# Field-pair interactions of a recommendation tower: pairs inside a stage carried by full blocks, ScalarE's row sums cut into quarters

## The chip, the core and the metric

One core of one Trainium2 chip runs the kernel. The metric is device time in microseconds (us) of one execution; lower is better. The engines are TensorE (PE, with PEld for its weight loads), VectorE (DVE), ScalarE (ACT), GpSimd (POOL) and SyncE (SP, which here only issues DMAs).

## What is computed

A batch of 512 samples looks up 32 embedding rows of 64 values, one from each table. For each of the 496 pairs of fields (i, j) a scalar is formed from the two embeddings and a 64 x 64 matrix of that pair, and a small three-layer network follows:

```python
e  = stack([tbl_f[ids[:, f]] for f in range(32)])            # 512 x 32 x 64
kp = einsum('bpe,fpe,bpf->bp', e[:, row], kernel, e[:, col])  # 496 pairs, row < col
h  = concatenate([kp, dense_ctx], axis=1)                     # 512 x 512
h  = maximum(h @ W_top1 + b_top1, 0)
h  = maximum(h @ W_top2 + b_top2, 0)
y  = h @ W_top3
```

All arithmetic is fp32.

## The kernel before

**Stages.** The 32 fields are laid out as 16 stages of two fields. Stage J's factor is a 128 x 512 tile: 64 embedding rows of field 2J in partitions 0 to 63, those of field 2J+1 in partitions 64 to 127, samples along the columns. Stages 0 to 2 ("hot") are made from small tables by one-hot matmuls (L566, until 28.7 us). The others are looked up by GpSimd, eight indirect DMAs a stage, and turned on TensorE by four transposes (a "turn", L577) into the one PSUM tile t_ps, from which ScalarE copies the factor (L475). The next turn waits for that copy.

**Blocks.** A block (m, J) with m < J does the four pairs between two stages: two matmuls of 64 x 128 weights (L604 on array rows 0 to 63, L605 on rows 64 to 127), each recorded as two passes, into the two banks of one of three u_ps buffers. VectorE multiplies the result by factor m (L540) into prod. A round of four strips of prod, two blocks, is summed over partitions by four 128 x 32 matmuls (L626, a "sum", eight records) into z_ps. In 32 of the 120 blocks ("batch blocks", L598) the operands change places; VectorE writes the product (L523) into a ring of XP = 4 slots, and ScalarE sums the rows of one block with 16 ACTIVATE instructions that accumulate (L483).

**Pairs inside a stage.** The 16 pairs (2m, 2m+1) are done by eight single blocks (m, m), each for two stages: two 64 x 64 matmuls (L601 on rows 64 to 127 and columns 0 to 63, L602 on rows 0 to 63 and columns 64 to 127), two half-height products (L535, L536), and one strip.

**Order.** `plan()` writes the order of turns, blocks and sums out ahead, from constants: when a lookup lands, what a block, a sum and a turn cost. PE follows `steps`, ACT follows `act_steps`, in which turn copies and row sums are mixed; DVE follows the blocks and three bank copies (z_sb, L516). A single block (m, m) needs stage m+1; all others need stage J. The step "batch" comes after the last block and waits for all row sums; the last sums and the network follow. A block n on PE waits for the product of block n - 3. SP loads the pair matrices in 12 chunks, each after a block two chunks back has gone.

In what follows the *half shape* is 64 x 128 (L604, L605, L598), the *quarter shape* 64 x 64 (L601, L602), and a sum's shape 128 x 32, a turn's 128 x 128.

Of the kernel before, what the change touches and what calls it, by code (L numbers as in the profile page):

```python
# [11 lines left out]
P = 128  # L12
# [3 lines left out]
STRIPS = 4  # L16
# [3 lines left out]
XP = 4  # L20
# [12 lines left out]
LOOKUP_US, LANDS_US, FIRST_LOOKUP_US = 5.0, 3.5, 9.5  # L33
# [7 lines left out]


# [29 lines left out]
def blocks():  # L72

    out = []
    for J in range(NJ):
        if J % 4 == 3:
            out += [(J - 3, J - 3), (J - 1, J - 1)]
# [5 lines left out]
        out += [(m, J) for m in (others[end:] if units else others)]  # L85
    return out


def single(block):
    return block[0] == block[1]  # L90


def quad_of(block):

    m, J = block
    q = m - (m - FIRST_QUAD) % 2
    return (q - FIRST_QUAD) // 2 if not single(block) and q in BATCH_UNITS.get(J, ()) else None
# [7 lines left out]
def block_width(block):  # L105
    return E if single(block) else P


def strips_of(block):

    m, J = block
    if single(block):
        return [((2 * m, 2 * m + 1), (2 * m + 2, 2 * m + 3))]
    return [((2 * m, j), (2 * m + 1, j)) for j in (2 * J, 2 * J + 1)]


def rounds():


    out, strip = [], STRIPS  # L120
    for n, block in enumerate(blocks()):
        if quad_of(block) is not None:
            continue
        if strip == STRIPS:
            out.append([])
            strip = 0
        out[-1].append((n, strip))
        strip += len(strips_of(block))
        assert strip <= STRIPS
    return out  # L130
# [16 lines left out]
def z_rows():  # L147

    order = field_order()
    row = np.full((NBANK, P), -1, np.int64)  # L150
    for g, parts in enumerate(rounds()):
        k, r = bank_of(g)
        for n, first in parts:
            for s, halves in enumerate(strips_of(blocks()[n])):
                for h, (i, j) in enumerate(halves):
                    row[k, 32 * (first + s) + 2 * r + h] = pair_index(*sorted((order[i], order[j])))
# [23 lines left out]
def columns():  # L180

    return [0] + list(np.cumsum([block_width(b) for b in blocks()]))


def needs(block):

    return block[1] + 1 if single(block) else block[1]


def plan():  # L190
# [8 lines left out]
    ends = {parts[-1][0]: g for g, parts in enumerate(all_rounds)}  # L199
# [3 lines left out]
    turned, product, act_steps, queue, reduced = {}, {}, [], [], []  # L203
    todo, pending, fresh, burst = list(range(NJ)), [], [], 0

    def reduce(until, count):

        nonlocal act
# [14 lines left out]
    def add_sum():  # L223
        nonlocal pe, dve
        g = pending.pop(0)
        steps.append(("sum", g))
        pe = max(pe, product[all_rounds[g][-1][0]]) + SUM_US
# [6 lines left out]
    for n in range(len(block)):  # L234
        while needs(block[n]) not in turned:
            while len(pending) > 1 and max(pe, product[all_rounds[pending[0]][-1][0]]) + SUM_US <= landed[todo[0]]:
                add_sum()
            turn()
            if needs(block[n]) in turned and pending and product[all_rounds[pending[0]][-1][0]] <= pe:
                add_sum()  # L240
        steps.append(("block", n))
        pe = max(pe, turned[needs(block[n])], product.get(n - NU, 0)) + BLOCK_US
# [31 lines left out]
def build(nc, ids, tables, kern, dense, w1, b1, w2, b2, w3, sel, ident_d, hot_ids_d, hot_rows_d, out):  # L274
# [3 lines left out]
    block, at = blocks(), columns()  # L278
# [10 lines left out]
    with ctx:  # L289
# [10 lines left out]
        k_sb = sb("k_sb", [P, at[-1]])  # L300
# [37 lines left out]
        hot_rows_in = sem("hot_rows_in")  # L338
        t_in = [sem(f"t_in{i}") for i in range(2 * len(HOT_STAGES))]
# [20 lines left out]

        def chunk_of(n):
            return next(c for c in range(chunks) if n < edges[c + 1])

        def round_of(n):

            return next((g, s) for g, parts in enumerate(all_rounds) for i, s in parts if i == n)
# [44 lines left out]
        def _(sp):  # L411
# [4 lines left out]
            def load_chunk(c):  # L416
                a, z = at[edges[c]], at[edges[c + 1]]
                sp.dma_start(k_sb[:, a:z], kern[:, a:z]).then_inc(k_in[c], 16)
# [10 lines left out]
            for c in range(EARLY_CHUNKS, chunks):  # L429
                sp.wait_ge(u_ready, edges[c - CHUNKS_AHEAD])  # L430
                load_chunk(c)
            sp.dma_start(w1_sb[:, :, :], w1).then_inc(weights_in, 16)
# [26 lines left out]
        def _(act):  # L459
# [12 lines left out]
            for what, n in act_steps:  # L472
# [3 lines left out]
                elif what == "reduce":  # L476
                    act.wait_ge(prod_ready, batch_blocks[n] + 1)
                    for h in range(2):
                        for t in range(2):
                            for i in range(4):  # L480
                                one = batch_prod[:, n % XP, h, (4 * t + i) * E:(4 * t + i + 1) * E]
                                z = batch_row(n // 2, h, i)
                                last = act.activation(one, one, ACT.Copy, accum_out=batch_z[:, 2 * (n % 2) + t, z:z + 1])  # L483
                    last.then_inc(reduced, 1)
# [14 lines left out]
        def _(dve):  # L499
# [12 lines left out]
            for what, n in steps:  # L512
# [13 lines left out]
                elif what == "block":  # L526
# [5 lines left out]
                    u = u_ps[n % NU]  # L532
                    if single(block[n]):
                        dve.wait_ge(x_ready, rank[m + 1] + 1)
                        dve.tensor_tensor(prod[0:E, g % TS, s, :], u[0:E, 0, :], factor[0:E, m, :], ALU.mult)  # L535
                        dve.tensor_tensor(prod[E:P, g % TS, s, :], u[E:P, 1, :], factor[E:P, m + 1, :],  # L536
                                          ALU.mult).then_inc(prod_ready, 1)
                    else:
                        dve.wait_ge(x_ready, rank[m] + 1)
                        dve.tensor_tensor(prod[:, g % TS, s:s + 2, :], u[:, :, :],  # L540
                                          factor[:, m:m + 1, :].to_broadcast([P, 2, B]),
                                          ALU.mult).then_inc(prod_ready, 1)

        @block_ctx.tensor
        def _(pe):
            pe.wait_ge(zeros_ready, 1)
            loaded = 0
            for what, n in steps:
# [30 lines left out]
                elif what == "block":  # L579
# [5 lines left out]
                    pe.wait_ge(x_ready, rank[needs(block[n])] + 1)  # L585
# [4 lines left out]
                    k = k_sb[:, at[n]:at[n + 1]]  # L590
                    if n in batch_blocks:
                        half = batch_blocks.index(n) % 2
                        k = k_sb[:, at[n - half]:at[n - half + 2]]
# [19 lines left out]
                elif what == "sum":  # L613
# [8 lines left out]
                    pe.wait_ge(prod_ready, all_rounds[n][-1][0] + 1)  # L622
# [84 lines left out]
```

## Time and profile before

| | us |
|---|---|
| median of three runs (231.85 to 232.16) | 232.1 |
| the profiled execution, device time | 231.93 |
| its span, first to last instruction | 230.0 |
| PE busy | 220.8 (96%) |
| DVE busy | 171.8 (75%) |
| ACT busy | 137.4 (60%) |
| POOL busy | 101.2 (44%) |

Starts of instructions are measured; a matmul's end is modelled (one pass is shown with 0.59 us although the next of the same shape starts 0.43 us later), so the text reads PE by the distance between starts. "[1.99 <-ACT factor L475]" behind a row is the idle time of the engine before it and what ended it; "issue" names nothing.

### The profile page before, as it was taken

The page shows a single profiled execution, that of the slowest core. Times are in us where ns is not written, and L with a number is a line of the kernel's source. Part 1 is how long each engine was busy: PE and PEld are TensorE (multiplying, and loading weights), DVE is VectorE, ACT ScalarE, POOL GpSimd, SP SyncE. Part 2 cuts the span into 40 slices and gives each one's busy share as a digit, 9 for nine tenths or more (in the row PEclk, how much of TensorE's full clock was granted, in tenths as well). Part 3 has the DMA queues.
Part 4 walks back from the last instruction along what each step waited for, and adds up shares of the span by engine and source line. Part 5 has one row for each costly group of instructions (what it writes and reads, how often), then busy time and mean ns, then how long its engine had stood idle before and what let it go on. Part 6 is the DMA issues. An engine that isn't in the chain of part 4 may idle for free.

```text
span 230.0 us, 4178 instructions
## 1 busy us (share of the span) xinstructions
PE 220.8 (96%) x1244; PEld 89.7 (39%) x1244; DVE 171.8 (75%) x188; ACT 137.4 (60%) x1049; POOL 101.2 (44%) x108
## 2 busy tenths in 40 slices
PE   7999989899979699999999999998999999999995
PEld 2333333234243335544254444542453333333441
DVE  0899778874959589799899879889988989830100
ACT  0031021101948595999999989999999997010222
POOL 4788777777777777777777740000000000000000
PEclk9999999999999999999999999999999999999999
DMA  6795124421141151151231510300910000000000
GB/s 178 211 297 217 23 51 138 122 70 23 35 154 26 29 157 27 31 161 31 51 139 30 162 25 0 128 1 0 342 34 0 1 3 0 0 3 0 0 0 0
DMA packets 8201, 16.68 MB, mean 73 GB/s; under 512 B 2930, under 2 KB 3318, under 8 KB 8052
## 3 DMA queue, kind: packets, MB, share of 16 engines
q1 hardware_dynamic: 3496, 11.38, 14.9%
q0 software_dynamic: 3328, 3.41, 7.6%
q10 hardware_dynamic: 1356, 1.64, 2.6%
q8 instruction: 10, 0.16, 0.3%
q14 instruction: 11, 0.09, 0.1%
HBM read 16.42 MB, written 0.00 MB: 71 GB/s over the span
## 4 chain that ended last, share of the span: by engine, by line
PE 82%; ACT 13%; DVE 2%; issue 2%; DVEq 0%
PE u_ps L604 27%; PE z_ps L626 16%; ACT early L483 12%; PE u_ps L598 10%; PE u_ps L566 9%; PE u_ps L601 3%; PE u_ps L406 3%; PE t_ps L551 3%; PE t_ps L577 3%; PE u_ps L638 2%; PE t_ps L406 1%; PE u_ps L632 1%; ACT factor L475 1%; PE u_ps L642 1%; PE u_ps L605 1%
## 5 line engine op out<-in xcount | busy, mean ns | idle before, releaser
L483 ACT ACTIVATE early<-early 128x64 f32<-128x64 f32 x512 | 122.3, 246 | 11.6 <-DVE early L523 11.6
L540 DVE TENSOR_TENSOR prod<-u_ps,factor 128x1024 f32<-128x1024 f32 x88 | 102.7, 1217 | 13.3 <-PE u_ps L605 12.9
L483 ACT ACTIVATION_READ_ACCUMULATOR early<-early 128x1 f32 x512 | 98.4, 192 | 0.0
L604 PE MATMUL u_ps<-factor,k_sb 64*128 64x512 f32 x176 | 84.5, 604 | 1.3 <-issue 0.7
L605 PE MATMUL u_ps<-factor,k_sb 64*128 64x512 f32 x176 | 84.7, 605 | 0.0
L453 POOL DMA_INDIRECT gathered<-in_tbl,ids_sb x72 | 67.9, 943 | 21.9 <-issue 21.9
L604 PEld LDWEIGHTS u_ps<-factor,k_sb 64*128 64x128 f32 x176 | 30.1, 186 | 45.5 <-issue 42.5
L626 PE MATMUL z_ps<-prod,sel_sb 128*32 128x512 f32 x368 | 46.5, 601 | 0.0
L523 DVE TENSOR_TENSOR early<-u_ps,quads 128x1024 f32<-128x1024 f32 x32 | 38.0, 1219 | 8.6 <-PE u_ps L598 7.7
L453 POOL DMA_INDIRECT quads<-in_tbl,ids_sb x32 | 33.1, 1035 | 12.0 <-issue 9.4
L598 PE MATMUL u_ps<-k_sb,factor 64*128 64x256 f32 x256 | 31.5, 384 | 2.0 <-ACT factor L475 2.0
L598 PEld LDWEIGHTS u_ps<-k_sb,factor 64*128 64x128 f32 x256 | 23.9, 187 | 15.1 <-issue 8.4
L605 PEld LDWEIGHTS u_ps<-factor,k_sb 64*128 64x128 f32 x176 | 29.6, 186 | 0.0
L510 DVE TENSOR_SCALAR h_sb<-early,hot_rows 128x512 f32<-128x512 int32 x48 | 20.2, 491 | 5.8 <-DMA early<-in_hot_ids 5.8
L475 ACT COPY factor<-t_ps 128x512 f32<-128x512 f32 x13 | 7.4, 569 | 23.8 <-PE t_ps L577 23.8
L566 PE MATMUL u_ps<-h_sb,early 125*64 125x512 f32 x96 | 20.8, 593 | 0.0
L626 PEld LDWEIGHTS z_ps<-prod,sel_sb 128*32 128x32 f32 x368 | 8.5, 108 | 26.5 <-DVE prod L540 10.0
L566 PEld LDWEIGHTS u_ps<-h_sb,early 125*64 125x64 f32 x96 | 6.8, 136 | 13.5 <-issue 6.8
L475 ACT COPY factor<-u_ps 128x512 f32<-128x512 f32 x3 | 1.8, 586 | 13.9 <-PE u_ps L566 13.9
L516 DVE COPY z_sb<-z_ps 128x512 f32<-128x512 f32 x3 | 2.0, 683 | 10.2 <-PE z_ps L626 10.2
L601 PE MATMUL u_ps<-factor,k_sb 64*64 64x512 f32 x16 | 8.5, 611 | 1.2 <-issue 1.2
L491 ACT ACTIVATE h_sb<-t_ps,b_sb 128x512 f32<-128x512 f32 x1 | 0.7, 687 | 14.7 <-PE t_ps L632 14.7
(37 smaller groups left out, 85.1 us busy)
## 6 DMA issues: line engine op xcount, KB each, us to landing
k_sb<-in_kern SPq DMA_DIRECT2D x4, 768.0 KB, 4.3
k_sb<-in_kern SPq DMA_DIRECT2D x4, 736.0 KB, 4.3
early<-in_hot_ids SPq DMA_DIRECT2D x6, 256.0 KB, 5.0
early<-in_tbl ACTq DMA_DIRECT2D x6, 224.0 KB
gathered<-in_tbl,ids_sb POOLq DMA_INDIRECT x72, 2.5
w_sb<-in_w SPq DMA_DIRECT2D x1, 1024.0 KB, 5.9
k_sb<-in_kern SPq DMA_DIRECT2D x1, 704.0 KB, 3.9
quads<-in_tbl,ids_sb POOLq DMA_INDIRECT x32
```

The lines of the kernel that those rows point to most:

```text
L453: pool.indirect_dma_start(lookup_sb(J, t)[:, h * E:(h + 1) * E], None, tables[f], bass.IndirectOffsetOnAxis(ap=ids_sb[:, t, f:f + 1], axis=0),
L475: act.copy(factor[:, n, :], turn_ps(n)).then_inc(x_ready, 1)
L483: last = act.activation(one, one, ACT.Copy, accum_out=batch_z[:, 2 * (n % 2) + t, z:z + 1])
L510: dve.tensor_scalar(hot[:, pair % RING, h, :], hot_ids[:, 2 * i + h, :], hot_rows[:, c:c + 1], None, ALU.is_equal).then_inc(hot_ready, 1)
L523: dve.tensor_tensor(batch_prod[:, w % XP, :, :], u_ps[n % NU][:, :, :], by.rearrange("p q t c -> p q (t c)").to_broadcast([P, 2, B]), ALU. ...
L540: dve.tensor_tensor(prod[:, g % TS, s:s + 2, :], u[:, :, :], factor[:, m:m + 1, :].to_broadcast([P, 2, B]), ALU.mult).then_inc(prod_ready, 1)
L566: last = pe.matmul(to[h * E:(h + 1) * E, :], t_raw[:, 2 * i + h, c, :], hot[0:HOT_ROWS, pair % RING, h, :], start=c == 0, stop=c == HOT_CH ...
L598: last = pe.matmul(u[:, h, 4 * E * t:4 * E * (t + 1)], factor[rows, J, b:b + P], k[rows, :], start=True, stop=True)
L601: pe.matmul(u[0:E, 0, :], k[E:P, :], factor[E:P, m, :], start=True, stop=True)
L604: pe.matmul(u[:, 0, :], k[0:E, :], factor[0:E, J, :], start=True, stop=True)
L605: last = pe.matmul(u[:, 1, :], k[E:P, :], factor[E:P, J, :], start=True, stop=True)
L626: last = pe.matmul(z_ps[32 * c:32 * c + 32, :], sel_sb[:, 30 - 2 * r:62 - 2 * r], prod[:, n % TS, c, :], start=r == 0, stop=last_of_bank(n))
```

## The change

- The eight single blocks go. For eight of the 120 blocks, (1,2), (3,4), ... (13,14) and (0,15), called NEXT, the pair (2m, 2J+1) is replaced by the pair (2m, 2m+1). Such a block has one matmul of the half shape on rows 0 to 63 and two of the quarter shape on rows 64 to 127, one for each half of the columns.
- The 8 pairs pushed out, and the 8 pairs inside the stages J of the NEXT blocks, go into four *rest* blocks, listed as (J, J) for J = 4, 8, 12 and 15: four quarter-shape matmuls, one for each quarter of the array, and one full product. Two of the four need a factor in the other half of the partitions; SP brings it by two DMAs (`swap_fields`) from `factor` into a new tile `swapped`.
- There are 124 blocks where there were 128, and still 46 sums.
- The row sums of a batch block are planned in quarters of four ACTIVATEs, so that a turn copy can stand between quarters. The ring for batch products has XP = 6 slots.
- Two constants of the plan change (a lookup lands 2.7 us after its issue, not 3.5; the first lookup starts at 5.6, not 9.5), and with them where turns stand. The new order begins: turns 0 to 2, (0,1), (0,2), (1,2), turn 3, (0,3), turn 4, (1,3), (2,3), (0,4), (1,4), two sums, turn 5.

```diff
-XP = 4
+XP = 6
-LOOKUP_US, LANDS_US, FIRST_LOOKUP_US = 5.0, 3.5, 9.5
+LOOKUP_US, LANDS_US, FIRST_LOOKUP_US = 5.0, 2.7, 5.6
+NEXT = [(m, m + 1) for m in range(1, NJ - 1, 2)] + [(0, NJ - 1)]
+RESTS = {b[1]: (a, b) for a, b in zip(NEXT[::2], NEXT[1::2])}
...
 def strips_of(block):
     m, J = block
-    if single(block):
-        return [((2 * m, 2 * m + 1), (2 * m + 2, 2 * m + 3))]
-    return [((2 * m, j), (2 * m + 1, j)) for j in (2 * J, 2 * J + 1)]
+    if is_rest(block):
+        return [((2 * b, 2 * b + 1), (2 * b + 1, 2 * a)) for a, b in RESTS[J]]
+    out = [[(2 * m, j), (2 * m + 1, j)] for j in (2 * J, 2 * J + 1)]
+    if block in NEXT:
+        out[1][0] = (2 * m, 2 * m + 1)
+    return out
...
         while queue and (max(act, queue[0]) < until or len(reduced) < count):
-            act = max(act, queue.pop(0)) + REDUCE_US
-            act_steps.append(("reduce", len(reduced)))
-            reduced.append(act)
+            act = max(act, queue[0]) + REDUCE_US / 4
+            act_steps.append(("reduce", (len(reduced), quarter)))
+            quarter = (quarter + 1) % 4
+            if not quarter:
+                queue.pop(0)
+                reduced.append(act)
...
+            def swap_fields(i):
+                a, b = RESTS[block[rests[i]][1]][0]
+                sp.wait_ge(x_ready, rank[b] + 1)
+                if i:
+                    sp.wait_ge(u_ready, rests[i - 1] + 1)
+                sp.dma_start(swapped[0:E, :], factor[E:P, b, :]).then_inc(swapped_in, 16)
+                sp.dma_start(swapped[E:P, :], factor[0:E, a, :]).then_inc(swapped_in, 16)
...
             for c in range(EARLY_CHUNKS, chunks):
+                for i, n in enumerate(rests):
+                    if edges[c - 1 - CHUNKS_AHEAD] <= first_with(block[n][1]) < edges[c - CHUNKS_AHEAD]:
+                        swap_fields(i)
                 sp.wait_ge(u_ready, edges[c - CHUNKS_AHEAD])
                 load_chunk(c)
...
-                    elif single(block[n]):
-                        pe.matmul(u[0:E, 0, :], k[E:P, :], factor[E:P, m, :], start=True, stop=True)
-                        last = pe.matmul(u[E:P, 1, :], k[0:E, :], factor[0:E, m + 1, :], start=True, stop=True)
+                    elif is_rest(block[n]):
+                        pe.wait_ge(swapped_in, 2 * 16 * (rests.index(n) + 1))
+                        a, b = RESTS[J][1]
+                        pe.matmul(u[0:E, 0, :], k[0:E, 0:E], swapped[0:E, :], start=True, stop=True)
+                        pe.matmul(u[E:P, 0, :], k[E:P, E:P], swapped[E:P, :], start=True, stop=True)
+                        pe.matmul(u[0:E, 1, :], k[E:P, 0:E], factor[E:P, b, :], start=True, stop=True)
+                        last = pe.matmul(u[E:P, 1, :], k[0:E, E:P], factor[0:E, a, :], start=True, stop=True)
+                    elif block[n] in NEXT:
+                        pe.matmul(u[:, 0, :], k[0:E, :], factor[0:E, J, :], start=True, stop=True)
+                        pe.matmul(u[0:E, 1, :], k[E:P, 0:E], factor[E:P, m, :], start=True, stop=True)
+                        last = pe.matmul(u[E:P, 1, :], k[E:P, E:P], factor[E:P, J, :], start=True, stop=True)
                     else:
                         pe.matmul(u[:, 0, :], k[0:E, :], factor[0:E, J, :], start=True, stop=True)
                         last = pe.matmul(u[:, 1, :], k[E:P, :], factor[E:P, J, :], start=True, stop=True)
```

## Rows read from the trace of the kernel before

**Rows 1.** Windows: stretch, length, busy us of each engine, granted clock, DMA share, GB/s

```profile
28.71:201.08 172.37, 167.23 (x1031) 70.00 (x1029) 148.53 (x137) 129.97 (x1038) 80.85 (x86) 1.00 0.23 66
```

**Rows 2.** Timeline, PE and PEld, 30.5 to 32.6 us: start, duration, engine, line

```profile
30.54 0.59 PE L604 MATMUL u_ps<-factor,k_sb 64*128 64x512 f32 x1
30.54 0.19 PEld L604 LDWEIGHTS u_ps<-factor,k_sb 64*128 64x128 f32 x1 [0.23 <-issue]
30.96 0.59 PE L604 MATMUL u_ps<-factor,k_sb 64*128 64x512 f32 x1
...
31.49 0.13 PEld L601 LDWEIGHTS u_ps<-factor,k_sb 64*64 64x64 f32 x1 [0.76 <-issue]
31.49 0.64 PE L601 MATMUL u_ps<-factor,k_sb 64*64 64x512 f32 x1
...
31.97 0.59 PE L601 MATMUL u_ps<-factor,k_sb 64*64 64x512 f32 x1
```

**Rows 3.** Timeline, PE: turns and sums, and the block behind each

```profile
44.68 0.66 PE L577 MATMUL t_ps<-ident,quads 128*128 128x128 f32 x4
46.06 0.67 PE L604 MATMUL u_ps<-factor,k_sb 64*128 64x512 f32 x1 [0.72 <-issue]
...
62.13 0.64 PE L626 MATMUL z_ps<-prod,sel_sb 128*32 128x512 f32 x4
...
63.13 0.66 PE L577 MATMUL t_ps<-ident,gathered 128*128 128x128 f32 x4
63.72 1.07 PE L626 MATMUL z_ps<-prod,sel_sb 128*32 128x512 f32 x8
65.94 0.61 PE L601 MATMUL u_ps<-factor,k_sb 64*64 64x512 f32 x1 [1.15 <-issue]
...
74.95 1.06 PE L626 MATMUL z_ps<-prod,sel_sb 128*32 128x512 f32 x8
78.00 0.92 PE L598 MATMUL u_ps<-k_sb,factor 64*128 64x256 f32 x6 [1.99 <-ACT factor L475]
```

**Rows 4.** Chain that ended last, 56 to 80 us: start, length, what

```profile
69.73 7.75 ACT early L483 x64
77.48 0.48 ACT factor L475
```

**Rows 5.** Timeline, PE: first passes of blocks that started late

```profile
57.87 0.59 PE L604 MATMUL u_ps<-factor,k_sb 64*128 64x512 f32 x1
...
58.87 0.66 PE L604 MATMUL u_ps<-factor,k_sb 64*128 64x512 f32 x1
...
60.00 0.67 PE L604 MATMUL u_ps<-factor,k_sb 64*128 64x512 f32 x1
...
61.13 0.61 PE L601 MATMUL u_ps<-factor,k_sb 64*64 64x512 f32 x1
...
126.36 0.59 PE L604 MATMUL u_ps<-factor,k_sb 64*128 64x512 f32 x1
...
126.99 0.66 PE L604 MATMUL u_ps<-factor,k_sb 64*128 64x512 f32 x1
...
157.54 0.60 PE L604 MATMUL u_ps<-factor,k_sb 64*128 64x512 f32 x1
...
159.20 0.67 PE L604 MATMUL u_ps<-factor,k_sb 64*128 64x512 f32 x1 [0.60 <-DVE prod L540]
```

**Rows 6.** Timeline, DVE: products merged (x is their count)

```profile
70.74 5.77 DVE L540 TENSOR_TENSOR prod<-u_ps,factor 128x1024 f32<-128x1024 f32 x5
...
156.10 1.22 DVE L523 TENSOR_TENSOR early<-u_ps,quads 128x1024 f32<-128x1024 f32 x1 [0.36 <-ACT early L483]
```

**Rows 7.** Timeline, ACT: the copy behind the last row sum

```profile
201.77 0.59 ACT L487 COPY z_sb<-t_ps 128x512 f32<-128x512 f32 x1 [7.58 <-PE t_ps L611]
```

**Rows 8.** Line L453, lookups: ns min/median/max, first and last start; landing

```profile
L453 POOL DMA_INDIRECT gathered<-in_tbl,ids_sb x72: 940/944/947, 45.9 to 134.5; - x72
...
DMA to landing us min/median/max: 2.4/2.5/4.1
```

More of the change, by code:

```diff
@@ L84, in blocks, with is_rest @@
             out += [(q, J), (q + 1, J)] + [(m, J) for m in others[first:end]]
-        out += [(m, J) for m in (others[end:] if units else others)]
+        out += [(m, J) for m in (others[end:] if units else others)] + [(J, J)] * (J in RESTS)
     return out
-def single(block):
+def is_rest(block):
     return block[0] == block[1]
@@ L96, in quad_of, with contracted @@
     q = m - (m - FIRST_QUAD) % 2
-    return (q - FIRST_QUAD) // 2 if not single(block) and q in BATCH_UNITS.get(J, ()) else None
+    return (q - FIRST_QUAD) // 2 if not is_rest(block) and q in BATCH_UNITS.get(J, ()) else None
 def batch_units():
     return [n for n, b in enumerate(blocks()) if quad_of(b) is not None and (b[0] - FIRST_QUAD) % 2 == 0]
-def block_width(block):
-    return E if single(block) else P
 def strips_of(block):
     m, J = block
-    if single(block):
-        return [((2 * m, 2 * m + 1), (2 * m + 2, 2 * m + 3))]
-    return [((2 * m, j), (2 * m + 1, j)) for j in (2 * J, 2 * J + 1)]
-def rounds():
[L120 to L130, printed above, removed]
+    if is_rest(block):
[4 more added lines that the diff above has]
+    return out
+def contracted(block):
+    return ((0, 1), (1, 0)) if is_rest(block) else ((0, 0), (1, 1))
+def rounds():
+    left = [n for n, block in enumerate(blocks()) if quad_of(block) is None]
+    return [left[i:i + 2] for i in range(0, len(left), 2)]
 def bank_of(g):
@@ L152, in z_rows @@
         k, r = bank_of(g)
-        for n, first in parts:
+        for c, n in enumerate(parts):
             for s, halves in enumerate(strips_of(blocks()[n])):
                 for h, (i, j) in enumerate(halves):
-                    row[k, 32 * (first + s) + 2 * r + h] = pair_index(*sorted((order[i], order[j])))
+                    row[k, 32 * (2 * c + s) + 2 * r + h] = pair_index(*sorted((order[i], order[j])))
     for u, n in enumerate(batch_units()):
@@ L177, in chunk_edges @@
     return edges
[L180 to L187, printed above, removed]
 def plan():
@@ L226, in add_sum @@
         steps.append(("sum", g))
-        pe = max(pe, product[all_rounds[g][-1][0]]) + SUM_US
+        pe = max(pe, product[all_rounds[g][-1]]) + SUM_US
         if last_of_bank(g):
@@ L234, in plan @@
     for n in range(len(block)):
-        while needs(block[n]) not in turned:
-            while len(pending) > 1 and max(pe, product[all_rounds[pending[0]][-1][0]]) + SUM_US <= landed[todo[0]]:
+        while block[n][1] not in turned:
+            while len(pending) > 1 and max(pe, product[all_rounds[pending[0]][-1]]) + SUM_US <= landed[todo[0]]:
                 add_sum()
             turn()
-            if needs(block[n]) in turned and pending and product[all_rounds[pending[0]][-1][0]] <= pe:
+            if block[n][1] in turned and pending and product[all_rounds[pending[0]][-1]] <= pe:
                 add_sum()
         steps.append(("block", n))
-        pe = max(pe, turned[needs(block[n])], product.get(n - NU, 0)) + BLOCK_US
+        pe = max(pe, turned[block[n][1]], product.get(n - NU, 0)) + BLOCK_US
         batch = quad_of(block[n]) is not None
@@ L276, in build @@
     ALU, ACT = mybir.AluOpType, mybir.ActivationFunctionType
-    block, at = blocks(), columns()
+    block = blocks()
     edges = chunk_edges()
@@ L299, in build @@
         factor = sb("factor", [P, NJ, B])
-        k_sb = sb("k_sb", [P, at[-1]])
+        k_sb = sb("k_sb", [P, len(block), P])
+        swapped = sb("swapped", [P, B])
         w1_sb = sb("w1_sb", [P, NBANK, H1])
@@ L359, in build, with first_with @@
         y_out = sem("y_out")
+        rests = [n for n, b in enumerate(block) if is_rest(b)]
+        def first_with(J):
+            return next(n for n, b in enumerate(block) if b[1] == J)
         def chunk_of(n):
@@ L364, in round_of @@
         def round_of(n):
-            return next((g, s) for g, parts in enumerate(all_rounds) for i, s in parts if i == n)
+            return next((g, 2 * parts.index(n)) for g, parts in enumerate(all_rounds) if n in parts)
         ring_stages = [J for J in dma_stages() if not FIRST_QUAD <= J < FIRST_QUAD + 2 * NQ]
@@ L429, in _ @@
             for c in range(EARLY_CHUNKS, chunks):
+                for i, n in enumerate(rests):
+                    if edges[c - 1 - CHUNKS_AHEAD] <= first_with(block[n][1]) < edges[c - CHUNKS_AHEAD]:
+                        swap_fields(i)
                 sp.wait_ge(u_ready, edges[c - CHUNKS_AHEAD])
                 load_chunk(c)
+            for i, n in enumerate(rests):
+                if first_with(block[n][1]) >= edges[chunks - 1 - CHUNKS_AHEAD]:
+                    swap_fields(i)
             sp.dma_start(w1_sb[:, :, :], w1).then_inc(weights_in, 16)
@@ L476, in _ @@
                 elif what == "reduce":
[L477 to L484, printed above, removed]
+                    w, quarter = n
+                    h, t = divmod(quarter, 2)
+                    if quarter == 0:
+                        act.wait_ge(prod_ready, batch_blocks[w] + 1)
+                    for i in range(4):
+                        one = batch_prod[:, w % XP, h, (4 * t + i) * E:(4 * t + i + 1) * E]
+                        z = batch_row(w // 2, h, i)
+                        last = act.activation(one, one, ACT.Copy, accum_out=batch_z[:, 2 * (w % 2) + t, z:z + 1])
+                    if quarter == 3:
+                        last.then_inc(reduced, 1)
                 elif what == "batch":
@@ L584, in _ @@
                         loaded += 1
-                    pe.wait_ge(x_ready, rank[needs(block[n])] + 1)
+                    pe.wait_ge(x_ready, rank[block[n][1]] + 1)
                     if n >= NU:
@@ L589, in _ @@
                         pe.wait_ge(x_ready, n + 1)
-                    k = k_sb[:, at[n]:at[n + 1]]
+                    k = k_sb[:, n, :]
                     if n in batch_blocks:
                         half = batch_blocks.index(n) % 2
-                        k = k_sb[:, at[n - half]:at[n - half + 2]]
+                        k = k_sb[:, n - half:n - half + 2, :].rearrange("p n c -> p (n c)")
                         for t in range(2):
@@ L664, in oriented @@
         return one if fi < fj else one.T
-    at = columns()
-    kt = np.empty((P, at[-1]), np.float32)
-    for n, (m, J) in enumerate(blocks()):
-        k = kt[:, at[n]:at[n + 1]]
-        if m == J:
-            k[E:] = oriented(2 * m, 2 * m + 1)
-            k[:E] = oriented(2 * m + 3, 2 * m + 2)
-        else:
-            for h in range(2):
-                for i in range(2):
-                    k[h * E:(h + 1) * E, i * E:(i + 1) * E] = oriented(2 * m + i, 2 * J + h)
+    kt = np.empty((P, len(blocks()), P), np.float32)
+    for n, block in enumerate(blocks()):
+        for halves, rows in zip(strips_of(block), contracted(block)):
+            for i, (pair, h) in enumerate(zip(halves, rows)):
+                kt[h * E:(h + 1) * E, n, i * E:(i + 1) * E] = oriented(*pair)
     sel = np.zeros((P, 62), np.float32)
```

31 lines of the change are left out of this document (14 added, 17 removed).

## The prediction

> **What bounds the kernel now.** I read the busy shares first, then the windows by stage, then PE's timeline pass by pass. The table above has PE at 96%. The change touches only the stretch between the hot stages and the last sums: 172.37 us in which PE is shown busy for 167.23 at the full granted clock of 1.00, DVE for 148.53 and ACT for 129.97 [rows 1]. So PE's stream of passes sets the length, and the questions are what a slot of this stream costs and where it stops.
>
> *A slot.* Passes of one shape follow each other every 0.42 to 0.43 us, and the next weights load beside the running pass (the load at 30.54, for the pass at 30.96) [rows 2]. The half-shape pass has its twin L605 on the other rows at the same time; a block is two such steps, 0.86. Where the shape changes, from L604 to L601, the distance is 31.49 - 30.96 = 0.53, 0.10 more, and the weight load starts only with the new pass, at 31.49: nothing of the new shape is begun while the old one runs. The second L601 pass then comes after 0.48, 0.05 more, which I read as the load that was not covered [rows 2]. A sum is 1.00 with its change (62.13 to 63.13), a turn 0.59 (63.13 to 63.72) [rows 3].
>
> *Stops.* From the distances between starts, each less the slot it should have: turn 5 to the block that needs it 1.38 - 0.59 = 0.79; the sum at 63.72 takes 2.22, a stop of 1.22; the one at 74.95 takes 3.05, a stop of 2.05 [rows 3]. The last is explained by the chain: ACT sums rows for 7.75 us without a break, 69.73 to 77.48, copies turn 8 only then, and PE goes on at 78.00 [rows 3, 4]; the one before it is of the same make. Blocks at 57.87, 58.87 and 60.00 take 1.00, 1.13 and 1.13 where 0.86, 0.86 and 0.96 were due, 0.58 in all: a long run of blocks meets DVE's pace, five products in 5.77, or 1.14 apart [rows 5, 6]. At 126.99 a second pass is followed after 0.63, 0.20 too late, and 157.54 to 159.20 is 1.66 instead of 0.86, 0.80 too late [rows 5]; there DVE had waited 0.36 for ACT's row sums, because the batch ring was full [rows 6]. Sum of these: 0.79 + 1.22 + 2.05 + 0.58 + 0.20 + 0.80 = 5.64. Stops of 0.1 are left out. One more, behind turn 3, stays: block (0,3) stands right behind it and waits for its copy as turn 4 does now.
>
> **The change, part by part.**
>
> *Eight singles out, four rests in.* Every block is 0.86 of stream on PE: 4 x 0.86 = 3.4 less. A rest has four quarter matmuls; that all four run at once no row shows, only that two quarters on opposite corners do (L601 and L602, a single block's two). Bounds: 0.86 each if all run, 1.72 if by twos, so 0 to 3.4 in total; I take 0, since four matmuls on separate columns of the array run together in a sum, eight passes in 1.00 [rows 3]. DVE saves too (two products become one), beside PE's stream, for nothing.
>
> *Shape changes of the new order.* Counting neighbours of unlike shape in the two step lists between turn 3 and the last block, the NEXT blocks taken as half shape: 84 now, 82 after. 2 x 0.10 = 0.2 less.
>
> *The NEXT blocks.* This is the term that decides. The half-shape matmul uses rows 0 to 63, the quarters rows 64 to 127, so they touch no common part of the array. If they ran side by side, as L604 and L605 do, a NEXT block would cost 0.86, nothing extra. If the rule of [rows 2] holds here also, the quarters begin only after the half is through: 0.10 for the change, 0.05 for the load, 0.86 for the quarters, 1.01 more. In the list two NEXT blocks ((9,10) and (0,15)) have half-shape blocks behind them in the same run, which need a further change and load, some 0.2 each (the load of twice the columns estimated at twice 0.05); two are followed by a rest, which saves a change and a load of 0.15 each. 8 x 1.01 + 0.4 - 0.3 = 8.2. Bounds 0 and 8.2. I take 8.2: the row is of the same two shapes, and what it shows is a load that does not run ahead across a change of shape, while loads within one shape always do. No row shows two shapes on separate rows, so this stays open. In the Trainium skill, TensorEngine Tiling (Array Packing), Key Properties, says that changing the tiling mode, not just the tile, drains TensorE; by that rule the term is 8.2, without it 0. The 0.10 at the change agrees with it.
>
> *Row sums in quarters, ring of six.* The instructions are the same 512. Turn 7's copy now stands after six quarters instead of eight, turn 8's after seven. For turn 7: PE reaches it one NEXT block and its change later, so ACT is there first and the 1.22 goes. For turn 8: one quarter is 7.75 / 8 = 0.97, so at most 2.05 - 0.97 = 1.08 stays; PE gets there later by the next item's 0.4, and DVE delivers the product sooner without a single's two products ahead of it; I take 0.3, bounds 0 and 1.1. With six slots the full ring goes and with it the 0.20 and 0.36 of the 0.80; the bank copy in the same place stays, 0.4. ACT's own end: now it has 7.58 to spare behind its last row sum [rows 7], and its work is not longer, so the batch step doesn't wait.
>
> *Turns earlier.* Turn 5 no longer stands right ahead of a block of its stage: 0.79 goes. The run of seven blocks becomes one of six, (3,7) to (5,7): 0.4 of the 0.58 stays. Could PE reach a turn ahead of its lookup? The 72 lookups of the ring, stages 7 to 15, run from 45.9 to 134.5, so 10 us a stage, and land 2.5 after issue [rows 8]: stage 7 by 58, stage 8 by 68. Turn 7 comes at 63.13 now [rows 3], 5 behind. A stage of eight blocks, two sums and a turn is 8 x 0.86 + 2 x 1.00 + 0.59 = 9.5 without its changes, and later stages are longer than the 10 us between landings, so the margin stays until the stop ahead of turn 8 is gone and grows from stage 9 on. Saved by turn 8 are at most 0.79 + 1.22 + 1.7. Nothing, then, but within 1 to 2 us of something.
>
> *The swaps.* Eight DMAs on SP behind a chunk load that has been released, with a wait that is long fulfilled, and ahead of a wait that comes at least four blocks later: nothing queued behind them is late. Their data is asked for some blocks ahead of each rest. Cost 0; if a landing took as long as the slowest lookup, 4.1 [rows 8], it would still be inside the six blocks, 6 x 0.86 = 5.2, between the block that releases the first swap and the first rest.
>
> *Sum.* -3.4 - 0.2 + 8.2 - (5.64 - 0.3 - 0.4 - 0.4 = 4.5) = +0.1. The profiled execution is 231.93 with a span of 230.0, 0.2 under the median of 232.1; so 232.0 and 232.2, and I give 232.1. The tail behind the last block is unchanged.
>
> **The rivals.**
>
> *Side by side (chance 0.27).* The quarters of NEXT run beside the half: -3.4 - 0.2 - 4.5 = -8.1, 224.0. For it: separate rows; the two halves of a block run like this now, though they stand in the program one behind the other. Against it: [rows 2]. The Trainium skill's TensorE: Matmul & The Clock Gate, Part 3, The mechanism, would have weight loads run beside running matmuls wherever the row group differs, which is this rival. ACT would then end nearer to PE, by some 4 us, still ahead.
>
> *The two quarters of NEXT one after the other (0.07).* They share rows 64 to 127 and differ in columns. If matmuls that share rows can't run together in this shape, 8 x 0.86 = 6.9 more, 239. It decides from 0.1 a block on (0.8 in all). Against it: the four strips of a sum share all rows and run together [rows 3].
>
> *The copies don't get through (0.05).* The quarters are planned by estimates; if ACT is behind its plan, turn 8's copy waits as now and turn 7's as well: 1.22 + 1.7 more, 235.0. That would be the change not doing what it says. Against it: the release at 77.48 follows the order on ACT directly.
>
> **How the numbers follow.** Forecast 0.61, the three rivals 0.39. The forecast's own range is 231.2 to 233.2: stops kept from 0 to 2.2 instead of 1.1, and the stops of 0.1. With 0.27 for the first rival the range must reach it: 223.5 to 233.2; left out are the two dear rivals, 0.12. Some 0.2%, 0.46 us, is what a measurement can tell from no change. Of the forecast's 0.61, 0.17 lie below 231.6, 0.32 within, 0.12 above. Faster 0.27 + 0.17 = 0.44, same 0.32, slower 0.12 + 0.12 = 0.24.
>
> **What would show it.** In a NEXT block of the changed kernel: whether the quarters' first pass starts beside the half's first (side by side) or some 0.96 after it (0.86 + 0.10). In a rest: four passes within 0.03. Before block (3,8): PE's stop behind turn 8, 0.3. DVE: no idle ended by ACT. The forecast is wrong if quarters start beside halves; if it holds, PE's passes are some 8 us longer and its stops 4.5 shorter.

## The result, and the profile after

The changed kernel takes 233.63 us (median of 20 runs, 233.25 to 234.09); the kernel before, run beside it, 232.16 (20 runs). The ratio is 1.0043, with a 95% interval of 1.0023 to 1.0063: slower by 0.4%, where no change was forecast. The kernel before has runs near 232.2 at a mean granted clock of 1.00 and others near 234 at 0.993; the ratios in this text mix the two, against the first kind alone they are 0.2 to 0.4% higher, and where less counts the text goes by the traces.

The profiled execution took 233.59 with a span of 231.8 (before: 231.93 and 230.0), 0.7% more. Its page, part 1, busy us of each engine:

```profile
PE 224.0 (97%) x1260; PEld 91.2 (39%) x1260; DVE 166.0 (72%) x176; ACT 138.1 (60%) x1049; POOL 102.0 (44%) x108
```

Its windows, the stretch from the first block to the batch step, which answers to [rows 1] (same columns):

```profile
28.65:202.85 174.20, 171.32 (x1046) 70.64 (x1044) 142.98 (x125) 130.66 (x1038) 81.33 (x87) 1.00 0.24 71
```

The stretch is 174.20 long where it was 172.37: all of the loss, 1.8, lies here, at the same clock of 1.00. The tail behind it is 28.95 against 28.92. DVE's work fell by 5.55, and nothing came of it.

The timeline of the changed kernel at one NEXT block, PE and PEld (start, duration, engine, line); a turn stands behind it. It answers to [rows 2]:

```profile
60.97 1.02 PE L623 MATMUL u_ps<-factor,k_sb 64*128 64x512 f32 x2
...
61.92 0.13 PEld L624 LDWEIGHTS u_ps<-factor,k_sb 64*64 64x64 f32 x1 [0.76 <-issue]
61.92 0.64 PE L624 MATMUL u_ps<-factor,k_sb 64*64 64x512 f32 x1
...
61.92 0.64 PE L625 MATMUL u_ps<-factor,k_sb 64*64 64x512 f32 x1
...
62.40 0.59 PE L624 MATMUL u_ps<-factor,k_sb 64*64 64x512 f32 x1
...
62.92 0.33 PE L592 MATMUL t_ps<-ident,gathered 128*128 128x128 f32 x1
```

The two passes of the half shape (L623, rows 0 to 63) go first; the quarters (L624, L625, rows 64 to 127) load and start 0.95 later, both at once. The block takes 62.92 - 60.97 = 1.95 where an ordinary one takes 0.86.

A rest block, the same view: four quarters within 0.02, twice, and the next block 1.02 behind the first pass.

```profile
145.01 0.64 PE L618 MATMUL u_ps<-swapped,k_sb 64*64 64x512 f32 x1
145.02 0.64 PE L619 MATMUL u_ps<-swapped,k_sb 64*64 64x512 f32 x1
145.03 0.64 PE L620 MATMUL u_ps<-factor,k_sb 64*64 64x512 f32 x1
145.03 0.64 PE L621 MATMUL u_ps<-factor,k_sb 64*64 64x512 f32 x1
...
146.03 1.78 PE L613 MATMUL u_ps<-k_sb,factor 64*128 64x256 f32 x14
```

Turn 8 and its sum, which answer to 74.95 and 78.00 of [rows 3]: the next block comes 74.26 - 73.02 = 1.24 after the sum's start, a stop of 0.24 where it was 2.05.

```profile
73.02 1.07 PE L649 MATMUL z_ps<-prod,sel_sb 128*32 128x512 f32 x8
74.26 2.00 PE L613 MATMUL u_ps<-k_sb,factor 64*128 64x256 f32 x16 [0.17 <-ACT factor L490]
```

And two stops that the kernel before does not have in these places. The first, timeline of PE and DVE, around sums 13 and 14:

```profile
87.70 2.34 DVE L540 TENSOR_TENSOR early<-u_ps,quads 128x1024 f32<-128x1024 f32 x2
...
88.10 1.06 PE L649 MATMUL z_ps<-prod,sel_sb 128*32 128x512 f32 x8
...
89.97 0.68 DVE L533 COPY z_sb<-z_ps 128x512 f32<-128x512 f32 x1
...
90.79 1.07 PE L649 MATMUL z_ps<-prod,sel_sb 128*32 128x512 f32 x8 [1.63 <-DVE z_sb L533]
```

Sum 13 (88.10) is the last of the first z_ps bank and sum 14 (90.79) the first of the next use. In the new order they are neighbours; before, four blocks stood between. Sum 14 waits until DVE has copied the bank (89.97, for 0.68), and DVE has two products to finish first (87.70 to 89.97). The distance is 2.69 where two adjacent sums need 0.89: 1.80 of stop. The same three steps in the kernel before, sum 13, the copy, sum 14, where PE comes to sum 14 well after the copy:

```profile
87.72 1.06 PE L626 MATMUL z_ps<-prod,sel_sb 128*32 128x512 f32 x8
...
89.21 0.68 DVE L516 COPY z_sb<-z_ps 128x512 f32<-128x512 f32 x1
...
92.36 1.92 PE L626 MATMUL z_ps<-prod,sel_sb 128*32 128x512 f32 x16
```

The second, PE's timeline at turn 5, then the chain of waits between 33 and 42 us (start, length, what):

```profile
39.04 1.93 PE L649 MATMUL z_ps<-prod,sel_sb 128*32 128x512 f32 x16
41.19 0.63 PE L592 MATMUL t_ps<-ident,quads 128*128 128x128 f32 x4 [0.22 <-DMA quads<-in_tbl,ids_sb]
```

```profile
35.40 5.65 DMA quads<-in_tbl,ids_sb
41.05 0.14 issue
```

The last lookup of the stage is 5.65 on its way. SP's queue in the same stretch, and the windows there (columns as in [rows 1], the DMA share last but one):

```profile
34.93 0.33 SPq L418 DMA_DIRECT2D k_sb<-in_kern  x1
35.30 0.54 SPq L426 DMA_DIRECT2D swapped<-factor  x1
35.89 0.58 SPq L427 DMA_DIRECT2D swapped<-factor  x1
```

```profile
36.00:38.00 2.00, 2.00 (x12) 0.79 (x10) 1.58 (x3) 0.10 (x1) 1.39 (x3) 1.00 1.00 269
38.00:40.00 2.00, 2.00 (x18) 0.64 (x20) 2.00 (x3) 0.00 (x0) 1.70 (x2) 1.00 0.92 288
```

A chunk of the pair matrices and the two swaps are issued within a microsecond, and all 16 DMA engines are full for some four. Before, the chunk alone went out earlier, and the same view of the kernel before has a single such stretch, at 0.86:

```profile
34.00:36.00 2.00, 2.00 (x12) 0.79 (x13) 1.14 (x2) 0.58 (x1) 1.39 (x3) 1.00 0.86 337
```

**Stops, place by place.** A slot is the distance from one step's start to the next when nothing holds PE up, a stop what the distance is longer. From the distances between starts, as the prediction did it:

| place | before | forecast | after |
|---|---|---|---|
| turn 5 | 0.79 | 0 | 0.29 |
| the sum behind turn 7 | 1.22 | 0 | 0 |
| the sum behind turn 8 | 2.05 | 0.3 | 0.24 |
| the long run of blocks | 0.58 | 0.4 | 0.50 |
| near 126 us | 0.20 | 0 | 0 |
| near 157 us | 0.80 | 0.4 | 0.35 |
| sum 13 to sum 14 | 0 | 0 | 1.80 |
| sum | 5.64 | 1.1 | 3.18 |

With the stop behind turn 3 and those of 0.1, which the prediction left out, the stretch holds 6.99 of stops before and 4.16 after, 2.83 fewer. It is 1.83 longer all the same, so PE's slots without stops grew by 4.66; the forecast had -3.4 - 0.2 + 8.2 = 4.6.

### The profile page after: what moved, and what is told of

Its sections match the earlier page's. It is cut to its first block, busy times and chain, and to the rows that moved or that the text cites. A ratio compares the mean times of both kernels' runs of the same rounds, so it can differ in the third digit from the quotient of the medians.

```text
span 231.8 us, 4199 instructions
## 1 busy us (share of the span) xinstructions
PE 224.0 (97%) x1260; PEld 91.2 (39%) x1260; DVE 166.0 (72%) x176; ACT 138.1 (60%) x1049; POOL 102.0 (44%) x108
## 4 chain that ended last, share of the span: by engine, by line
PE 72%; POOL 11%; issue 6%; ACT 4%; DVE 3%; DMA 3%; DVEq 0%
PE u_ps L627 25%; PE z_ps L649 17%; PE u_ps L613 11%; POOL quads L468 11%; PE u_ps L406 3%; PE u_ps L624 3%; ACT early L499 3%; PE u_ps L623 3%; PE t_ps L592 3%; DMA quads<-in_tbl,ids_sb 2%; PE u_ps L661 2%; DVE early L540 2%; PE t_ps L406 1%; DVE prod L556 1%; PE u_ps L655 1%
## 5 line engine op out<-in xcount | busy, mean ns | idle before, releaser
L556 DVE TENSOR_TENSOR prod<-u_ps,factor 128x1024 f32<-128x1024 f32 x92 | 107.8, 1218 | 26.1 <-PE u_ps L628 20.5
L499 ACT ACTIVATION_READ_ACCUMULATOR early<-early 128x1 f32 x512 | 97.3, 190 | 0.0
L627 PE MATMUL u_ps<-factor,k_sb 64*128 64x512 f32 x160 | 77.2, 605 | 0.9 <-ACT factor L490 0.7
L628 PE MATMUL u_ps<-factor,k_sb 64*128 64x512 f32 x160 | 77.3, 606 | 0.0
L627 PEld LDWEIGHTS u_ps<-factor,k_sb 64*128 64x128 f32 x160 | 27.6, 186 | 41.6 <-issue 38.0
L468 POOL DMA_INDIRECT quads<-in_tbl,ids_sb x32 | 33.9, 1060 | 12.0 <-issue 9.4
L613 PE MATMUL u_ps<-k_sb,factor 64*128 64x256 f32 x256 | 32.0, 386 | 0.2 <-ACT factor L490 0.2
L628 PEld LDWEIGHTS u_ps<-factor,k_sb 64*128 64x128 f32 x160 | 27.2, 186 | 0.0
L581 PEld LDWEIGHTS u_ps<-h_sb,early 125*64 125x64 f32 x96 | 8.0, 136 | 13.3 <-issue 6.9
```

The costliest lines, as they stand in the source:

```text
L468: pool.indirect_dma_start(lookup_sb(J, t)[:, h * E:(h + 1) * E], None, tables[f], bass.IndirectOffsetOnAxis(ap=ids_sb[:, t, f:f + 1], axis=0),
L556: dve.tensor_tensor(prod[:, g % TS, s:s + 2, :], u_ps[n % NU][:, :, :], by, ALU.mult).then_inc(prod_ready, 1)
L581: last = pe.matmul(to[h * E:(h + 1) * E, :], t_raw[:, 2 * i + h, c, :], hot[0:HOT_ROWS, pair % RING, h, :], start=c == 0, stop=c == HOT_CH ...
L613: last = pe.matmul(u[:, h, 4 * E * t:4 * E * (t + 1)], factor[rows, J, b:b + P], k[rows, :], start=True, stop=True)
L627: pe.matmul(u[:, 0, :], k[0:E, :], factor[0:E, J, :], start=True, stop=True)
L628: last = pe.matmul(u[:, 1, :], k[E:P, :], factor[E:P, J, :], start=True, stop=True)
```

## The experiments

Times are medians of several rounds; the stretch is from the first block to the batch step in the run's trace, and "stops" is the sum made as above (6.99 before, 4.16 after).

**e1_quarters: NEXT in one shape.** The changed kernel, the half-shape matmul of a NEXT block cut into two quarters:

```diff
-pe.matmul(u[:, 0, :], k[0:E, :], factor[0:E, J, :], start=True, stop=True)
+pe.matmul(u[0:E, 0, :], k[0:E, 0:E], factor[0:E, J, :], start=True, stop=True)
+pe.matmul(u[E:P, 0, :], k[0:E, E:P], factor[0:E, J, :], start=True, stop=True)
```

> The half-shape matmul of each NEXT block is written as two quarter-shape matmuls, so that a NEXT block has one shape. Theory: in the changed kernel the two shapes of a NEXT block run one after the other (1.95 us a block, its quarters start 0.95 after its half); with one shape all four quarters run at once as in a rest (1.02), and each of the eight blocks gets 0.86 to 0.95 shorter: 233.6 - 6.9 to 7.5 = 226.1 to 226.7, up to 1.5 more where new stops appear. Rival, quarters on the same rows run by twos when four are there: nothing is won, 233.6. Rival, PE is not what sets the end any more once it is 7 us faster (row sums on ACT or the lookups): 229 to 232.

Measured: 227.83, ratio to the kernel before 0.9795 [0.9757, 0.9834]; stretch 167.16, stops 4.38. The median is a microsecond above what was forecast, the profiled execution (227.13) nearer. The same NEXT block, PE's timeline:

```profile
60.01 0.64 PE L623 MATMUL u_ps<-factor,k_sb 64*64 64x512 f32 x1
60.01 0.64 PE L624 MATMUL u_ps<-factor,k_sb 64*64 64x512 f32 x1
60.02 0.64 PE L625 MATMUL u_ps<-factor,k_sb 64*64 64x512 f32 x1
60.03 0.64 PE L626 MATMUL u_ps<-factor,k_sb 64*64 64x512 f32 x1
...
61.03 0.66 PE L592 MATMUL t_ps<-ident,gathered 128*128 128x128 f32 x4
```

One more matmul in the block, and it takes 1.02 instead of 1.95. The same rows of the array, the same columns: only the shape is one. The stretch is 7.0 shorter with the stops at turn 5 (0.33 here) and between sums 13 and 14 still there.

**e6_plain: NEXT without quarters.** The changed kernel, a NEXT block with the two half-shape matmuls of an ordinary one; it leaves out the eight pairs (2m, 2m+1):

```diff
-                    elif block[n] in NEXT:
+                    elif False:
```

> The changed kernel with the eight NEXT blocks computed as plain blocks, two half-shape matmuls and no quarters: the eight pairs (2m, 2m+1) are left out and another product stands in their place; all else is the same. Theory: the price of two shapes in a block, 8 x 1.01 + 0.1 = 8.2, goes, and runs of plain blocks meet DVE's pace a little more, 0.2 to 1.0: 233.6 - 7.2 to 8.0 = 225.6 to 226.4, some 1.5 to 2 below the version with all quarters (227.8), which still pays for the change into and out of the quarter shape. Rival, the NEXT blocks cost by something else than shape (their other factor, their three matmuls): less than 6 is won, over 227.6.

Measured: 226.35, ratio 0.9718 [0.9672, 0.9764]; stretch 167.37, 6.83 shorter. Its stops are 5.49, 1.33 more than the changed kernel's, because PE now comes to turns before their lookups have landed. The table of PE's waits (line, what it waited for: us in total, times, longest):

```profile
PE t_ps L592 <- DMA quads<-in_tbl,ids_sb: 1.1, 2, 0.8
PE t_ps L592 <- DMA gathered<-in_tbl,ids_sb: 0.7, 1, 0.7
```

So the slots, the stretch without its stops, shrank by 6.83 + 1.33 = 8.16. That is the 8.2 which the prediction charged to the NEXT blocks.

**e4_blocks: the regrouping alone.** The changed kernel with XP = 4, whole row sums and the old constants of the plan:

```diff
-XP = 6
-LOOKUP_US, LANDS_US, FIRST_LOOKUP_US = 5.0, 2.7, 5.6
+XP = 4
+LOOKUP_US, LANDS_US, FIRST_LOOKUP_US = 5.0, 3.5, 9.5
...
-            act = max(act, queue[0]) + REDUCE_US / 4
-            act_steps.append(("reduce", (len(reduced), quarter)))
...
+            act = max(act, queue.pop(0)) + REDUCE_US
+            act_steps.extend(("reduce", (len(reduced), quarter)) for quarter in range(4))
...
```

> The changed kernel with ScalarE's part and the plan's constants as before: only the regrouped pairs. Theory: -3.4 for four blocks fewer, +8.2 for two shapes in NEXT blocks, +1.75 for the sum behind the bank copy, which comes with the new order; the copies' stops of before stay, except where the longer NEXT block hides them (up to 1.2): 232.1 + 6.5 - 0 to 1.2 = 237.4 to 238.6. Rival, the regrouping itself is cheap and something else made the changed kernel slow: 232 to 234.

Measured: 238.03, ratio 1.0229 [1.0186, 1.0272]; stretch 178.59, 6.22 longer than before; distances beyond the slots 8.64, 1.65 more. So 6.22 - 1.65 = 4.57 of slots, the same 4.6 once more. The stops of turns 7 and 8 are 2.28 and 0.71. PE's timeline behind the first of them:

```profile
67.29 3.68 PE L610 MATMUL u_ps<-k_sb,factor 64*128 64x256 f32 x16 [2.21 <-ACT factor L487]
70.81 0.59 PE L624 MATMUL u_ps<-factor,k_sb 64*128 64x512 f32 x1
```

These two blocks take 70.81 - 67.29 = 3.52, the same two in the changed kernel 1.83. The 1.70 between is in the 8.64 and is no stop: the trace has a granted clock of 1.00 up to 67.29 and of 0.50, the lower of TensorE's two levels (1.2 GHz), from 67.50 to 70.50, right behind PE's longest stop. Without it the stops are 6.94 against 6.99 and the stretch is 4.52 longer, and the profiled execution, 238.34, would be at 236.6, under the range that was expected: that the median lies inside is luck. The 1.80 between sums 13 and 14 is here too: it comes with the regrouping, not with the constants.

**e3_act: ScalarE's part alone.** The kernel before with XP = 6 and row sums in quarters:

```diff
-XP = 4
+XP = 6
...
-            act = max(act, queue.pop(0)) + REDUCE_US
-            act_steps.append(("reduce", len(reduced)))
+            act = max(act, queue[0]) + REDUCE_US / 4
+            act_steps.append(("reduce", (len(reduced), quarter)))
...
```

> The kernel before with ScalarE's part of the change alone: row sums in quarters and a batch ring of six, its blocks and constants as before. By its order turn 8's copy stands behind six quarters instead of eight, turn 7's still behind eight. Theory (ScalarE's copies and the full ring were the stops): of the 2.05 about 1.9 goes, the 1.22 stays, the ring's 0.20 and 0.4 of the 0.80 go: 232.1 - 2.5 = 229.6, between 229 and 230.5. Rival, the stops are given back behind: 231.5 to 232.1.

Measured: 230.12, ratio 0.9886 [0.9847, 0.9925]; stretch 169.69; stops 4.32. The 2.05 behind turn 8 is 0.15, the 0.20 near 126 is gone, the 0.80 near 157 is 0.35. The 1.22 behind turn 7 stays. So quarters and ring do what the prediction said of turn 8 and of the ring; turn 7, whose copy still stands behind eight quarters in this order, is not theirs alone.

**e5_turns: the constants alone.** The kernel before with the two constants:

```diff
-LOOKUP_US, LANDS_US, FIRST_LOOKUP_US = 5.0, 3.5, 9.5
+LOOKUP_US, LANDS_US, FIRST_LOOKUP_US = 5.0, 2.7, 5.6
```

> The kernel before with the plan's two landing constants of the change alone. Turn 5 moves ahead by a run of blocks, so its stop of 0.79 goes; turns 7 and 8 keep the whole row sums ahead of their copies, so 1.22 and 2.05 stay. Theory (each stop has its own place): 232.2 - 0.8 = 231.4, between 230.9 and 232.0. Rival, earlier turns alone take the copies' stops too: 229 to 230.

Measured: 230.15, ratio 0.9880 [0.9836, 0.9925], a microsecond better than forecast; stretch 170.06. Turn 5's stop is gone, as expected, but the order changed elsewhere as well: the run of seven blocks is broken by sums (0.58 gone), and turn 8 finds ACT nearer to free (1.21 instead of 2.05). Behind turn 7 1.02 stays, and 0.46 is new near 88 us. The two constants make every lookup land 4.7 earlier in the plan and move more turns than the one I had counted.

**e10_noregroup: ScalarE's part and the constants, without the regrouping.** e3 and e5 together, on the kernel before.

> The kernel before with ScalarE's part and the two constants of the change, without the regrouped pairs: what the change would give if the pairs stayed in single blocks. Theory (the parts add up save for turn 8's stop, which both shorten): 232.2 - 0.8 (turn 5) - 2.0 (turn 8) - 0.7 (the ring) - 0.2 (turn 7) = 228.5, between 227.8 and 229.2; the regrouping as it was made then costs 4.4 to 5.8. Rival, each part alone takes the same time away: 230.0.

Measured: 227.05, under the 227.8 to 229.2 expected, ratio 0.9734 [0.9705, 0.9762]; stretch 166.97, 5.4 shorter than before; stops 1.83. The two parts give more together than their sum (2.68 + 2.31 = 4.99): only with quarters and the earlier turn, which put the copy of turn 7 behind seven quarters instead of eight, does the 1.22 behind it go. Of PE's waits in this run two are still for ACT's factor copies, turns 4 and 8:

```profile
PE t_ps L582 <- ACT factor L478: 0.7, 1, 0.7
...
PE u_ps L603 <- ACT factor L478: 0.2, 1, 0.2
```

Against the changed kernel, which differs by the regrouping alone, the stretch is 7.2 shorter: 4.9 of slots and 2.3 of stops. The whole gain came from these two parts, and the regrouping ate more than all of it.

**e2_bank: sum 14 later.** The changed kernel, sum 14 set right ahead of sum 15, which is behind four more blocks and turn 10:

```diff
+    steps.remove(("sum", 14))
+    steps.insert(steps.index(("sum", 15)), ("sum", 14))
     return steps, act_steps
```

> The changed kernel with one step moved: sum 14, the first of the second bank, which now stands right behind sum 13, the last of the first bank, goes behind four blocks and turn 10, as in the kernel before. Theory: sum 14 has to wait there for DVE's copy of the first bank, which stands behind four products (a stop of 1.75 in the trace), and nothing takes the place of this stop: 233.6 - 1.75 = 231.9. Rival: the time is given back later, at turn 10 or where DVE is late: 233.0 to 233.6.

Measured: 232.32, ratio 0.9988 [0.9963, 1.0013]; stretch 172.75, 1.45 shorter; the time is 0.4 above the forecast. The 1.80 is gone; 0.26 of it comes back at the fourth block behind sum 13, where the bank copy stands between products on DVE, and PE waits for one of these, and turn 5 stops for 0.43 in this trace. With the two sums apart the changed kernel is level with the one before.

**e9_swap: the first swap earlier.** The changed kernel, the first pair of swaps issued ahead of the fourth chunk load instead of behind the next:

```diff
+            swap_fields(0)
             for c in range(EARLY_CHUNKS, chunks):
                 for i, n in enumerate(rests):
-                    if edges[c - 1 - CHUNKS_AHEAD] <= first_with(block[n][1]) < edges[c - CHUNKS_AHEAD]:
+                    if i and edges[c - 1 - CHUNKS_AHEAD] <= first_with(block[n][1]) < edges[c - CHUNKS_AHEAD]:
```

> The changed kernel with the first swap issued ahead of the fourth chunk load instead of right behind it: the two swap DMAs then run while the DMA engines are nearly idle, and not with the chunk beside the last lookup of stage 5. Theory (the swaps made that lookup land late, 41.05 in the changed kernel's trace, and turn 5 stopped 0.3 for it): the stop before turn 5 goes, the landing comes by 39, 233.6 - 0.3 = 233.3. Rival, the chunk load alone does it: the stop stays, 233.6.

Measured: 233.66, ratio 1.0004 [0.9985, 1.0023], beside 233.63 for the changed kernel on another chip: these times can't tell 0.3 us from nothing. The trace tells: SP's queue and PE at turn 5.

```profile
29.36 0.54 SPq L426 DMA_DIRECT2D swapped<-factor  x1
29.95 0.59 SPq L427 DMA_DIRECT2D swapped<-factor  x1
34.92 0.33 SPq L418 DMA_DIRECT2D k_sb<-in_kern  x1
```

```profile
39.03 1.92 PE L650 MATMUL z_ps<-prod,sel_sb 128*32 128x512 f32 x16
40.88 0.66 PE L593 MATMUL t_ps<-ident,quads 128*128 128x128 f32 x4
```

The chunk load stands where it stood, the swaps are gone from beside it, and turn 5 follows its sums after 1.85 instead of 2.15 without a wait. The DMA engines' share from 36 to 38 and from 38 to 40 us is 0.98 and 0.29 where it was 1.00 and 0.92. The stretch is 0.25 shorter. So the swaps, not the chunk load alone, had made the lookup late. How late changes from trace to trace: with the swaps in the old place turn 5 stops for 0.29 in the changed kernel, 0.33 in e1_quarters, 0.43 in e2_bank and not at all in e7_both.

**e7_both and e8_best: the repairs together.** e7 is e1 and e2 in one kernel. e8 adds e9's swap and puts turn 3 ahead of the first block:

```diff
+    steps.remove(("turn", 3))
+    steps.insert(steps.index(("block", 0)), ("turn", 3))
```

> The NEXT blocks all in quarters and sum 14 moved behind four blocks: both edits at once. Theory, the two add up: 227.8 - 1.4 = 226.4, between 226.0 and 227.0. Rival, what the second one gives is swallowed by a later stop of the faster stream: 227.3 to 227.8.

> As the last one, with turn 3 ahead of the first block (its rows lie there since 17 us; its copy then runs beside three blocks and the stop of 0.75 behind it goes) and the first swap ahead of the fourth chunk load, when the DMA engines are nearly idle, instead of beside the last lookups of stage 5 (turn 5's stop of 0.3 goes). Theory: 226.4 - 0.75 - 0.3 = 225.4, between 225.0 and 226.0. Rival, the lookups or DVE take over once PE is this early: 226.0 to 226.4.

Measured: e7 225.38, ratio 0.9678 [0.9634, 0.9723], better than forecast: stretch 165.26, stops 2.48; the stop at turn 5 happened to be absent in its trace too. e8 224.91, ratio 0.9658 [0.9612, 0.9704], the best of all: 0.1 under its expected range and 3.1% under the 232.2 of the kernel before. Its gain over e7 is 0.5, less than turn 3's stop of 0.75 alone, since another one opened. From its table of PE's waits:

```profile
PE t_ps L597 <- DMA gathered<-in_tbl,ids_sb: 0.8, 1, 0.8
```

Turn 8 (L597) now comes before its lookup has landed. PE has begun to run into POOL's pace of lookups, as in e6_plain.

## Why the prediction was wrong

**The NEXT blocks: right, in mechanism and size.** Two shapes on separate rows do not run side by side: 0.95 between their starts where 0.96 was written down. The charge of 8.2 is measured twice: e6_plain's slots are 8.16 shorter, and e4_blocks has 4.57 for the whole regrouping against 4.6. e1_quarters shows the cause: with one shape on the same rows and columns the block takes 1.02. The rule of the Trainium skill (TensorEngine Tiling (Array Packing), Key Properties) that a change of the tiling mode drains TensorE agrees with these starts, also for tiles on rows that the running matmuls don't touch. The rule of the Trainium skill (TensorE: Matmul & The Clock Gate, Part 3, The mechanism) that loads run ahead of running matmuls where the row group differs does not reach across a change of shape here: the quarters' load starts at 61.92, with the pass itself. The first rival, side by side, is out, and so is the second: the quarters of a block start within 0.01 of each other.

**Rests and shape changes: right.** Four quarters run at once, 0.86 plus the change and the load. The step lists have 84 and 82 changes of shape from the first block on; from turn 3 on, as the prediction has it, they have 81 and 80, 0.1 instead of 0.2. DVE's savings brought nothing, as said.

**ScalarE's part: right, with one wrong owner.** Turn 8's stop is 0.24 (0.3 forecast), the ring's stops went, the copy near 157 left 0.35 (0.4). The 1.22 behind turn 7 went too, but not by the quarters alone (e3_act keeps it), and a late PE is not needed: e10_noregroup, without a NEXT block, has it gone, where quarters and earlier turns come together.

**The stops of the new order: wrong, and this made the kernel slower instead of level.** The step that failed is the term for the stops, (5.64 - 0.3 - 0.4 - 0.4 = 4.5) of the sum, with its bounds of 0 to 2.2 for what is kept: it goes through the stops that the kernel before has, and puts new ones at nothing without a reason. I had gone through the new order for shape changes and for turns ("Nothing, then, but within 1 to 2 us of something"), but not for the third thing that orders PE, the z_ps bank. Two sums on either side of a bank's end had become neighbours by the regrouping (e4_blocks has this stop, e5_turns and e10_noregroup have not), and that cost 1.80, the largest stop of the changed kernel. e2_bank takes 1.45 of it away net. Forecast kept stops were 1.1; measured 3.18 lies outside the bounds.

**The swaps: priced at nothing, 0.29 measured.** The prediction looked at SP's queue alone: what waits behind the swaps and whether their data is in time. Both held. Whether PE could reach a turn ahead of its lookup was asked for stages 7 to 15 only, not for turn 5. What it did not look at is the resource they share with POOL's lookups, the DMA engines. The chunk load alone had kept them busy before as well, for half as long; with the turn earlier and the swaps beside the chunk, the landing moved behind PE's arrival. e9_swap shows it.

**The sum.** Forecast +0.1, measured +1.83 in the stretch. 1.80 and 0.29 are the two unseen stops; the run of blocks added 0.10; turn 8 and the place near 157 gave back 0.11, and some 0.4 more went the other way by stops of 0.1 that had not been counted. The range ended at 233.2 and the time is 233.63: a bound for a sum that must wait for a bank, two of DVE's products and the copy, 2.34 + 0.68 = 3.0, would have taken it in.

## What to carry to other kernels

When an odd piece of work is put into a block, give the whole block one tile shape, at the price of one more matmul: four quarters took 1.02 us, a half and two quarters 1.95. After steps are reordered, look for every pair that has become adjacent and ask what stands between them in the program: a bank's copy, a lookup, a buffer. A transfer is free only if its queue *and* the DMA engines are free; a turn or load that is moved earlier gives up its slack to whatever shares them.

## What was not expected of the hardware

- Quarters of two neighbouring blocks run at once. Where a rest stands behind a NEXT block, the rest's two quarters on rows 0 to 63 (L618, L621) start with the NEXT block's on rows 64 to 127; the two blocks take 2.8 together and not 1.95 + 1.02. So matmuls do not start in the order of the program: L621 is the last of the rest's four and starts 0.88 ahead of L619 and L620. PE's timeline of the changed kernel:

```profile
43.66 0.64 PE L624 MATMUL u_ps<-factor,k_sb 64*64 64x512 f32 x1
43.66 0.64 PE L625 MATMUL u_ps<-factor,k_sb 64*64 64x512 f32 x1
43.67 0.64 PE L618 MATMUL u_ps<-swapped,k_sb 64*64 64x512 f32 x1
43.69 0.64 PE L621 MATMUL u_ps<-factor,k_sb 64*64 64x512 f32 x1
...
44.57 0.59 PE L620 MATMUL u_ps<-factor,k_sb 64*64 64x512 f32 x1
44.57 0.59 PE L619 MATMUL u_ps<-swapped,k_sb 64*64 64x512 f32 x1
```

- Two swaps of 128 KB inside the chip beside one chunk of 768 KB kept the share of the 16 DMA engines at 1.00 and 0.92 for four microseconds, and a lookup behind them landed after 5.65 us where the median is 2.4.
- The granted clock fell to 0.50 behind PE's stop of 2.28 in e4_blocks, which cost 1.70 in the two blocks behind it; in the trace of the kernel before it is 1.00 behind the stop of 2.05.
